# Expert products through four buffers, shared products before the loop, and the guard of a division taken as a minimum

**Trace summary.** One profiled execution on the slowest core, in us unless ns is written; L12 is line 12 of the kernel. 1 busy time (PEld: TensorE's weight loads), 2 busy tenths in 40 slices (PEclk: granted clock), 3 DMA queues, 4 the chain that ended last, 5 costly groups with the idle time before them and its releaser, 6 DMA issues.

```text
span 511.2 us, 5715 instructions
## 1 busy us (share of the span) xinstructions
PE 398.4 (78%) x1629; PEld 253.3 (50%) x1636; DVE 358.2 (70%) x660; ACT 227.8 (45%) x446; POOL 245.5 (48%) x329
## 2 busy tenths in 40 slices
PE   0765897598999978966776259999999999923795
PEld 0544665354665544543455125655666665521453
DVE  5999739999779889757974735755755621128995
ACT  4400155276446545727775302233322223326984
POOL 3114201689798999603300044577686451113642
PEclk9998999799999989997998559999999999975999
DMA  7800000565355434200002169889889988250001
GB/s 233 346 1 0 1 0 6 212 200 171 121 166 177 149 130 166 80 0 1 1 1 83 37 205 401 292 297 345 306 321 356 309 289 293 87 183 3 10 32 42
DMA packets 23262, 77.37 MB, mean 151 GB/s; under 512 B 3424, under 2 KB 7904, under 8 KB 19648
## 3 DMA queue, kind: packets, MB, share of 16 engines
q1 hardware_dynamic: 19936, 69.94, 38.3%
q0 software_dynamic: 2208, 6.03, 3.9%
q10 hardware_dynamic: 1088, 1.05, 0.6%
HBM read 71.76 MB, written 5.24 MB: 151 GB/s over the span
## 4 chain that ended last, share of the span: by engine, by line
PE 50%; DVE 29%; issue 7%; ACT 5%; POOL 5%; DMA 3%; SPq 0%; DVEq 0%; ACTq 0%; POOLq 0%
PE bank L1798 16%; PE bank L1818 9%; PE bank L1611 6%; DVE fw L915 3%; DVE bw L918 3%; DVE hT L1142 2%; DVE fw L990 2%; PE bank L1541 2%; PE bank L1468 2%; PE bank L1809 2%; PE bank L1469 2%; PE bank L1470 2%; PE bank L1682 2%; DVE gl L1426 2%; PE bank L1702 2%
## 5 line engine op out<-in xcount | busy, mean ns | idle before, releaser
L1798 PE MATMUL bank<-gu,xbT 128*128 128x512 f32 x184 | 85.9, 611 | 0.9 <-ACT xbT L772 0.9
L1611 PE MATMUL bank<-hT,w2raw 128*128 128x512 f32 x128 | 69.2, 625 | 9.7 <-DVE hT L1142 9.5
L1339 DVE TENSOR_TENSOR hm<-bank,sl 128x512 f32<-128x512 f32 x23 | 15.9, 689 | 68.8 <-PE bank L1798 37.6
L677 ACT ACTIVATE rl<-bank 128x512 f32<-128x512 f32 x64 | 38.1, 596 | 56.2 <-PE bank L1470 54.9
L1468 PE MATMUL bank<-xlhi,w1hi 128*128 128x512 f32 x64 | 50.0, 781 | 7.1 <-POOL w1lo L432 5.5
L1142 DVE TENSOR_TENSOR hT<-bank,cwb 128x512 f32<-128x512 f32 x64 | 42.3, 661 | 17.2 <-PE bank L1611 13.8
L1798 PEld LDWEIGHTS bank<-gu,xbT 128*128 128x128 f32 x184 | 35.6, 196 | 37.2 <-issue 34.7
L1818 PE MATMUL bank<-dn,hT 128*128 128x256 f32 x184 | 45.2, 388 | 3.5 <-ACT hT L783 0.8
L489 POOL DMA_INDIRECT y_rows<-yb,dest_i x23 | 25.0, 1087 | 41.4 <-ACT yb L789 40.8
L927 DVE RECIPROCAL fw<-fw 128x256 f32<-128x256 f32 x24 | 41.6, 1732 | 0.0
L482 POOL DMA_INDIRECT xb<-cond_rows,row_i x23 | 26.4, 1149 | 28.8 <-PE bank L1784 15.2
(11 more groups left out here) (286 smaller groups left out, 918.7 us busy)
## 6 DMA issues: line engine op xcount, KB each, us to landing
gu<-in_gu SPq DMA_DIRECT2D x23, 1024.0 KB, 7.6
cwb<-cw_rows SPq DMA_DIRECT2D x32, 512.0 KB, 3.7
dn<-in_dn SPq DMA_DIRECT2D x23, 512.0 KB, 4.6
traw<-in_t SPq DMA_DIRECT2D x3, 1024.0 KB, 8.0
w1raw<-in_w SPq DMA_DIRECT2D x8, 256.0 KB, 4.5
w2raw<-in_w SPq DMA_DIRECT2D x8, 256.0 KB, 3.9
kT<-in_kt SPq DMA_DIRECT2D x4, 256.0 KB, 5.4
x<-in_x SPq DMA_DIRECT2D x2, 512.0 KB, 7.6
```

Source lines behind the costliest of these rows:

```text
L677: act.activation(rl[:, u % 3, :], bank[u % 4][:], ACT.Relu).then_inc(sem("r_ready"), 1)
L1611: pe.matmul(bank[4 + s][:], w2raw[:, e // 4 % 2, e % 4, :], hT[:, u % 2, :], start=(e == 0), stop=(e == E0 - 1), skip_group_check=True).th ...
L1798: ins = pe.matmul(bank[2 * (b % 2) + up][:], xbT[:, b % 2, k, :], gu[:, b % RING, k, up * I2:up * I2 + I2], start=(k == 0), stop=(k == KC ...
```

**Old kernel.**

| | before |
|---|---|
| median of three runs | 515.59 us |
| profiled execution | 513.02 us, span 511.2 us |
| TensorE busy | 398.4 us (78%) |
| VectorE busy | 358.2 us (70%) |
| GpSimd busy | 245.5 us (48%) |
| ScalarE busy | 227.8 us (45%) |
| expert loop, first to last multiply | 94.82 to 219.67 us |

**Task.**

```python
# cond: r = x, k = v = side input (4 x 256 x 256), channels independent
decay = exp(-exp(w)) * (0.5 + 0.5 * tf)            # tf: one number per batch
ek = exp(min(k, 30));  ekv = ek * v
nf, df = scan(a = a * decay + (ekv, ek))           # forward over the sequence
nb, db = the same scan, reversed
euk = exp(min(u + k, 30))
num = nf + nb - ekv + euk * v
den = df + db - ek + euk
out = sigmoid(r) * (num / max(den, 1e-8)) * (0.8 + 0.2 * tf)

# first feed-forward, 1024 tokens, 32 experts (8 chosen), latent width 128
cw = routing weights from sigmoid(x @ gate_w.T)    # zero where not chosen
x_lat = x @ fc1_w.T
h = square(relu(einsum('tl,eil->eti', x_lat, w1))) * cw.T[:, :, None]
routed = einsum('eti,eli->tl', h, w2) @ fc2_w.T
shared = square(relu(x @ shared_up_w.T)) @ shared_down_w.T
x = x + shared + routed
```

**Modification.** The multiplied products go to four buffers in `hx` in place of two in `hT`, and `z` is made four units ahead. The shared down products 1 to 3 are issued before the loop, into banks 4, 5 and 6. The two weight maxima and the first block of scans move ahead of the routing, the first two exponentials with them, and four quarters of the loop have a fifth unit. `max(den, 1e-8)` before the reciprocal becomes `min(1/den, 1e8)` in the operation that multiplies by the numerator, and the factor `0.8 + 0.2 tf` moves to `make_cond`. The loads of `w1` are issued one group earlier than those of `w2`, and GpSimd's split of `w1` comes one step earlier.

```diff
 def down_bank(v):
-    return bank[6]
+    return bank[(6, 4, 5, 6)[v]]
...
 for e in range(E0):
+    if e % 4 == 0 and 2 <= e // 4 + 1 < EG:
+        expert_w1(e // 4 + 1)
     if e % 4 == 0 and e >= 8:
-        expert_weights(e // 8, e // 4 % 2)
+        expert_w2(e // 4)
...
-    if part == "den" and n >= NBLK:
-        wkv_max(n)
...
-    if q % 2 and 2 <= q // 2 + 1 < EG:
+    if q % 2 == 0 and 2 <= q // 2 + 1 < EG:
         split_w1(q // 2 + 1)
-    if q in (6, 8):
+    if q in (9, 11):
...
-    if q in (10, 12):
+    if q in (13, 15):
...
 shared_first(1)
+wkv_exp(NBLK, 0)
+wkv_exp(NBLK + 1, 1)
 cond_high(0, (1,))
...
-def gain_max(n, p):
-    wait(dve, sem("sum_den"), n + 1)
-    dve.tensor_scalar(fw[:, p, 1, :], fw[:, p, 1, :], 1e-8, None, ALU.max).then_inc(sem("den_ready"), 1)
...
 def gain_out(n, l, blk, p):
-    dve.scalar_tensor_tensor(out=GT[:, l % 2, blk, :], in0=fw[:, p, 0, :], scalar=col(gf, blk),
-                             in1=fw[:, p, 1, :], op0=ALU.mult, op1=ALU.mult).then_inc(sem("G_ready"), 1)
+    dve.scalar_tensor_tensor(out=GT[:, l % 2, blk, :], in0=fw[:, p, 1, :], scalar=1e8,
+                             in1=fw[:, p, 0, :], op0=ALU.min, op1=ALU.mult).then_inc(sem("G_ready"), 1)
...
 for n in range(NBLK):
     for part in range(4):
         wkv_scan(n, 0, n, n % 2, part)
-        if n and part == 0:
-            first_max(n - 1)
...
 make_cond(0, 3)
+weight_max(0)
 cond_low(0, 1, 0)
 cond_low(0, 1, 1)
+for part in range(4):
+    wkv_scan(NBLK, 1, 0, 0, part)
 xl_low(1)
+weight_max(1)
...
-    wait(dve, sem("y_done"), u - 1)
-    dve.tensor_tensor(hT[:, u % 2, :], bank[u % 4][:], cwb[...], ALU.mult).then_inc(sem("h0_ready"), 1)
+    wait(dve, sem("y_done"), u - 3)
+    dve.tensor_tensor(hx[:, 0, u % 4, :], bank[u % 4][:], cwb[...], ALU.mult).then_inc(sem("h0_ready"), 1)
...
-for q in range(2 * EG):
+for q in range(1, 2 * EG):
     for j in range(4):
         wkv_scan(n, l, blk, p, j)
-        if q and j == 1:
+        if j == 1:
             gain_reciprocal(n - 1, 1 - p)
-        if q:
-            expert_h(4 * q - 4 + j)
+        if q > 1:
+            expert_h(u)
+            u += 1
...
+        if (q, j) in ((1, 0), (1, 3), (2, 1), (2, 3)):
+            add_shared(2 * q - 2 + j // 2)
+    if q in (5, 8, 11, 14):
+        expert_h(u)
+        u += 1
...
 def first_add(n, d, part, last):
-    wait(pe, sem("G_ready" if d == 0 else "den_ready"), n)
+    wait(pe, sem("G_ready" if d == 0 else "rden_ready"), n)
...
+expert_z(3)
 pe.wait_ge(sem("score_ready"), 3)
+shared_down(1)
+shared_down(2)
+pe.wait_ge(sem("sx_done"), 1)
+shared_down(3)
+pe.wait_ge(sem("sx_done"), 3)
 for u in range(UNITS):
-    if u + 3 < UNITS:
-        expert_z(u + 3)
...
-    if u in (18, 26, 34):
-        pe.wait_ge(sem("wscale_ready"), 2)
-        pe.wait_ge(sem("sx_done"), (u - 18) // 8 + 1)
-        shared_down((u - 18) // 8 + 1)
     expert_y(u)
+    if u + 4 < UNITS:
+        expert_z(u + 4)
```

More of the change, by code:

```diff
@@ L44 @@
 UNITS = 2 * E0
+EARLY = NBLK
 ROUND = 12582912.0
@@ L112, in build @@
         ubk = sb("ubk", [P, 4, B, KC])
-        gain = sb("gain", [P, B, KC])
         tfb = sb("tfb", [P, 4, B])
@@ L296, in _, with expert_w1, expert_w2 @@
                 sp.dma_start(dst[:], src).then_inc(sem("qb_in"), 16)
-            def expert_weights(i, o):
-                eg = 2 * i + o
+            def expert_w1(eg):
                 wait(sp, sem("w1_split"), eg - 1)
-                sp.dma_start(w1raw[:, o, :], w1_d[:, eg, :]).then_inc(sem(f"w1_in{o}"), 16)
+                sp.dma_start(w1raw[:, eg % 2, :], w1_d[:, eg, :]).then_inc(sem(f"w1_in{eg % 2}"), 16)
+            def expert_w2(eg):
                 wait(sp, sem("y_done"), 8 * eg - 8)
-                sp.dma_start(w2raw[:, o, :, :], w2_d[:, eg, :, :]).then_inc(sem(f"w2_in{o}"), 16)
-            expert_weights(0, 0)
-            expert_weights(0, 1)
+                sp.dma_start(w2raw[:, eg % 2, :, :], w2_d[:, eg, :, :]).then_inc(sem(f"w2_in{eg % 2}"), 16)
+            for eg in range(2):
+                expert_w1(eg)
+                expert_w2(eg)
             sp.wait_ge(sem("score_ready"), 3)
@@ L396, in wkv_kup @@
             def wkv_kup(n, l, blk):
-                pool.wait_ge(sem("sum_num"), n - 1)
+                if n >= NBLK + 2:
+                    pool.wait_ge(sem("sum_num"), n - 1)
                 pool.tensor_scalar(eu[:, n % 2, 1, :], kT[:, blk, :], ubk[:, l, blk // KC, blk % KC:blk % KC + 1], 30.0, ALU.add, ALU.min
                                    ).then_inc(sem("kup_ready"), 1)
-            def wkv_max(n):
-                pool.wait_ge(sem("sum_den"), n + 1)
-                pool.tensor_scalar(fw[:, n % 2, 1, :], fw[:, n % 2, 1, :], 1e-8, 0.0, ALU.max, ALU.add).then_inc(sem("den_ready"), 1)
             def wkv_sums(n, blk, p):
                 wait_alone("eu_ready", n + 1)
+                if n < NBLK + 2:
+                    pool.wait_ge(sem("sum_num"), n - 1)
                 pool.tensor_tensor(eu[:, p, 0, :], eu[:, p, 1, :], kT[:, blk, :], ALU.mult).then_inc(sem("euv_ready"), 1)
@@ L423, in _ @@
                 pool.tensor_tensor(eu[:, n % 2, 0, :], first_euk(n), kT[:, n, :], ALU.mult).then_inc(sem("euv_ready"), 1)
+            wkv_kup(NBLK, 1, 0)
+            wkv_kup(NBLK + 1, 2, 0)
             route_consts()
@@ L436, in _ @@
             split_w1(1)
-            wkv_kup(NBLK, 1, 0)
-            wkv_kup(NBLK + 1, 2, 0)
             for q in range(2 * EG):
@@ L442, in _ @@
                     wkv_kup(NBLK + q + 2, 1 + q % 2, q // 2 + 1)
-                if q % 2 and 2 <= q // 2 + 1 < EG:
+                if q % 2 == 0 and 2 <= q // 2 + 1 < EG:
                     split_w1(q // 2 + 1)
-                if q in (6, 8):
-                    raw = (q1raw, q2raw)[(q - 6) // 2]
+                if q in (9, 11):
+                    raw = (q1raw, q2raw)[(q - 9) // 2]
                     pool.wait_ge(sem("wscale_ready"), 2)
-                    pool.tensor_scalar(raw[:], raw[:], ws[:, 6 + (q - 6) // 2:7 + (q - 6) // 2], ROUND, ALU.mult, ALU.add
+                    pool.tensor_scalar(raw[:], raw[:], ws[:, 6 + (q - 9) // 2:7 + (q - 9) // 2], ROUND, ALU.mult, ALU.add
                                        ).then_inc(sem("q_round"), 1)
-                if q in (10, 12):
-                    o = (q - 10) // 2
+                if q in (13, 15):
+                    o = (q - 13) // 2
                     pool.wait_ge(sem("q_round"), o + 1)
@@ L688, in _ @@
             load_table(4, ACT.Exp)
-            wkv_exp(NBLK, 0)
             expert_relu(0)
@@ L692, in _ @@
             expert_relu(1)
-            wkv_exp(NBLK + 1, 1)
             for s in range(2):
@@ L696, in _ @@
                 act.activation(cwT()[:, HALF * s:HALF * s + HALF], bank[4 + s][0:E0, :], ACT.Copy).then_inc(sem("score_ready"), 1)
+            wkv_exp(NBLK + 2, 0)
             for u in range(1, UNITS):
@@ L700, in _ @@
                 expert_square(u)
-                if u % 4 == 0 and u // 4 + 1 < 2 * EG:
-                    wkv_exp(NBLK + u // 4 + 1, (u // 4 + 1) % 2)
+                if u % 4 == 0 and u // 4 + 2 < 2 * EG:
+                    wkv_exp(NBLK + u // 4 + 2, u // 4 % 2)
                 if u == UNITS - 3:
@@ L889, in _ @@
                               per_b[:, 2, :, :, :].to_broadcast(lbk), ALU.mult)
-            dve.tensor_copy(ubk[:], ul[:].rearrange("p l (o k) -> p l o k", o=1).to_broadcast(lbk))
-            chain(dve.tensor_copy(gain[:], per_b[:, 3, 0, :, :].to_broadcast([P, B, KC])))
+            chain(dve.tensor_copy(ubk[:], ul[:].rearrange("p l (o k) -> p l o k", o=1).to_broadcast(lbk)))
             decf = dec[:].rearrange("p l b k -> p (l b k)")
             ubf = ubk[:].rearrange("p l b k -> p (l b k)")
-            gf = gain[:].rearrange("p b k -> p (b k)")
             def col(ap, i):
@@ L904, in decay @@
             def decay(n, width):
-                col_n = bank[7][:, n - NBLK:n - NBLK + 1] if n >= NBLK else decf[:, n:n + 1]
+                col_n = bank[7][:, n - NBLK:n - NBLK + 1] if n >= NBLK and n != EARLY else decf[:, n:n + 1]
                 return col_n.to_broadcast([P, width])
@@ L919, in wkv_scan @@
                                            0.0, ALU.add, ALU.mult).then_inc(sem("scan_num" if part == 3 else "scan_den"), 1)
-            def gain_max(n, p):
-                wait(dve, sem("sum_den"), n + 1)
-                dve.tensor_scalar(fw[:, p, 1, :], fw[:, p, 1, :], 1e-8, None, ALU.max).then_inc(sem("den_ready"), 1)
             def gain_reciprocal(n, p):
-                wait(dve, sem("den_ready"), n + 1)
+                dve.wait_ge(sem("sum_den"), n + 1)
                 dve.reciprocal(fw[:, p, 1, :], fw[:, p, 1, :]).then_inc(sem("rden_ready"), 1)
             def gain_out(n, l, blk, p):
-                wait(dve, sem("sum_num"), n + 1)
-                wait(dve, sem("rden_ready"), n + 1)
-                dve.scalar_tensor_tensor(out=GT[:, l % 2, blk, :], in0=fw[:, p, 0, :], scalar=col(gf, blk),
```

(59 more changed lines are left out.)

**Effect.** The edit saved 3.3% of the run time.

The kernel after took 499.2 us (median of four runs, 498.69 to 499.61) against 516.4 us before (515.22 to 518.48): ratio 0.9666, interval 0.9622 to 0.971, so 3.3% faster, about 17 us. The two profiled executions lie at 513.02 and 499.61 us.

What follows compares the result with a forecast made beforehand. The loop was taken as bound by VectorE and TensorE waiting on each other, plus down products; after, a 99 us start, about 100 us of work and 4 of waiting end near 203, gaining 16 to 17: 500 us, range 495 to 508.

Steps and rivals of the forecast that it cites:

- The loop starts at about 99 us and its last multiply comes near 203 us: Expert loop: first expert product 3 to 4 us later, last multiply near 203 instead of 219.67 us, gaining 16 to 17.
- The 4 us of waiting that were added without a source: Expert loop: 4 us of leftover waiting added because VectorE's and TensorE's work were both close to 100 us.
- 10.4 us of down products out of the loop are won, less 3 to 4 us that stick out: Three shared down products leave the expert loop, saving 10.4 us; ahead of it they delay its start 3 to 4 us.
- GpSimd loses its guards and sends no wait on: GpSimd: its guards go and no other engine is held by it; no size was given.
- the rest is each waiting for the other through two buffers: Expert loop before, 124.9 us: beyond TensorE's 100 or VectorE's 115, mutual waiting through two buffers, plus the three down products.
- One group of scans and both maxima go to idle time: VectorE: one scan group and both weight maxima move to earlier idle time, leaving about 100 us of work from 99 us.
- Opening even: Ahead of the loop: some 2 us for exponentials and table loads moved forward, paid back by guards removed from opening scans.
- the two loads that were forecast: ScalarE before the routing scores: two table loads of 1.28 us each, with two exponentials, some 2 us on the path.
- give nothing: Guards removed after the opening lie beside a busy TensorE, so their removal gains no time.
- The way to a slower time, 518 us: VectorE holds the loop; down products (10.4) and table loads (2.6) stick out, only maxima and one scan group won; no separate chance.

**Why the prediction was right in time and wrong in two of its causes.**

The main cause of the measured gain is that two queues of nearly equal length were shortened at once in the expert loop. TensorE's lost three shared down products (3.45 us each), GpSimd's lost a guard of 1.08 us per block and splits `w1` sooner. In the profiled executions the loop took 125.4 us before, 124.0 with only the down products moved, 120.8 with only GpSimd relieved, 111.3 with both, and 107.2 with the whole change: 1.4 and 4.6 us for each alone, 14.1 for both. The medians agree within their noise: 517.8 us against 516.6 beside it with only the down products moved, 508.9 against 517.3 with only GpSimd relieved, 503.5 against 517.3 with both, and 499.2 with the whole change.

For eight units of the loop before, in the traces: TensorE 8 x 1.56 = 12.5 us, 15.9 us where a down product stands among them; VectorE twice 7.21 = 14.4 us; GpSimd, never idle, 16.6 to 16.8 us from one split of `w1` to the one after it (169.89, 186.52 and 203.29 us in the kernel with only the down products moved). In those 16.7 us stand two guards, about 2.2 us, and one operation that quantises a later layer's weights, 1.9 us; with the guards gone and the quantising in its old place the distance is 14.4 to 14.5 us (155.98, 170.48 and 184.90 us in the kernel with both edits), in the kernel after 14.6 us (166.10 to 180.69 us). From the first of the quantising operations on, GpSimd was the longest queue, and the prediction never summed it.

- **The time, 500 us forecast, 499.2 measured.** Inside the range of 495 to 508 us.
- **The loop starts at about 99 us and its last multiply comes near 203 us.** The first product came at 99.6 us and the last two multiplies ran back to back from 202.95 us. The 4 us of waiting that were added without a source came out as well: TensorE waited 3.8 us for multiplies in the loop. The right measure was TensorE's end, though: its last product came 14.3 us sooner, not 16 to 17. Before, the last unit's product started only 1 us behind its multiply; after, with VectorE up to four units ahead, some 3 us.
- **10.4 us of down products out of the loop are won, less 3 to 4 us that stick out.** True only in company. Put back alone into the finished kernel they cost 6.4 us up to the last product, 9.2 by the medians; taken out alone of the old one they gave nothing, because TensorE then waited 14.3 us for GpSimd.
- **"GpSimd loses its guards and sends no wait on."** No wait of TensorE for GpSimd is left in the kernel after, so the words came true. But they stood as a remark that added nothing to the gain, and that is a wrong step: GpSimd's part is worth 6.5 to 8.4 us alone, and undoing it in the finished kernel cost 9.0 us. The wait of 5.5 us for the split `w1` stood in the trace of before. Which share falls to the guard, which to the sooner split and which to the later quantising was not tried.
- **Before, "the rest is each waiting for the other through two buffers."** Wrong. With two buffers in the finished kernel the loop was 106.6 us, with four 107.2. VectorE waited 13.8 us for products in the kernel before; with the down products moved and GpSimd relieved, and still two buffers, 1.7 us. Those waits came from GpSimd and from the down products.
- **One group of scans and both maxima go to idle time.** They did: the first maximum ran at 61.72 us, inside a wait; the second, from 72.45 us, held the first routing step until 74.64 us, 0.25 us after the scores were ready. The loop with them inside, GpSimd relieved and the down products ahead, had VectorE busy 94.83 of 95 us and was 111.3 us long; with them out, a fifth unit in four groups and the rest of the change, 106.6 to 107.2.
- **Opening even.** Right: without the guards the opening ran 2 us sooner up to its last multiply of the condition (61.05 us against 63.02), the exponentials and their table load took that back, and the scores came at 74.00 against 73.95 us, the routing weights at 86.50 against 86.25 us. The timelines of ScalarE and VectorE after show where the 2 us went:

```profile
63.73 1.28 ACT L593 ACT_TABLE_LOAD   x1
65.02 0.72 ACT L593 ACTIVATE eu<-eu 128x256 f32<-128x256 f32 x2
65.65 1.07 ACT L613 ACTIVATE cThi<-bank 128x512 fp32r<-128x512 f32 x2
```

```profile
61.05 0.75 DVE L939 SCALAR_TENSOR_TENSOR cond<-bank,tfb,cond 128x512 f32<-128x512 f32 x1 [0.52 <-PE bank L1477]
...
66.26 1.29 DVE L946 TENSOR_TENSOR cTlo<-bank,cThi 128x512 fp32r<-128x512 f32 x2 [2.26 <-ACT cThi L613]
```

  The copy of the turned condition stands behind the load and the two exponentials; the second of the two loads that were forecast starts at 69.82 us. A load took 1.28 us; the Trainium skill, in "ScalarE: Activation LUTs", section "What ACT_TABLE_LOAD costs", gives about 1283 ns for it, which agrees, and about 1380 ns of drain on top, which this trace doesn't show: the operation before the load ends at 63.71 us, and the exponential starts at 65.02 us, as the load ends. The kernel with those exponentials left behind the routing was not tried.
- **The guards of the last layer's scans, removed behind the loop, "give nothing".** Nothing was seen: the stretch behind the loop took 291.1 us against 290.1.
- **Luck in the sum.** The loop after was added up from its own loads (a start at 99, about 100 us of work, 4 of waiting) and came out, so the wrong reading of the loop before did no harm. The gain of 16 to 17 us is helped by chance: the traces show 13.3, and the rest of the measured 17 lies between the quick profiled execution of before (513.02 us) and its median of 516.4, where no trace shows its place. The clock at the start of the loop (0.76 before, 1.00 after) was in no term.
- **The way to a slower time, 518 us, with VectorE holding the loop and the moved work sticking out whole,** did not come about in the finished kernel; moving the down products alone landed at 517.8 us, but through GpSimd. The 518 was loosely added: 515.6 + 10.4 + 2.6, less 4.85 for the scans and twice 2.2 for the maxima, gives 519.4.

**What to carry to other kernels.**

In a loop shared by several engines, sum each engine's work over the same number of units, the helper engine too, before crediting the removal of work: it is worth only the distance to the next longest queue. A wait of a few us for a helper can be a sign that it is level with the main engine; here it grew from 5.5 to 14.3 us when 10.4 us were taken from that engine. Test extra buffers by themselves: here the waits came from another engine's queue, and two more buffers did not shorten the loop.

**What the runs showed of the hardware.**

TensorE's clock at the entry of a loop is part of the loop's price: after a stretch with 2.03 us of work in 9 the first 10 us ran at a mean granted clock of 0.76 and the products took up to 1193 ns (median 592); with the stretch filled they started at 1.00 and none took over 697 ns. Work moved into a wait can thus pay twice. Long waits inside the loop brought slow products back: up to 1223 ns in the finished kernel with GpSimd's part undone (one wait of 2.8 us, clock 0.98 from 105 to 200 us), and up to 1061 ns in the old kernel with only the down products moved (waits up to 3.7 us, clock 0.96).

The opening ran at differing clocks where its code was the same: 0.90, 0.90, 0.80 and 0.85 from 40 to 75 us in the traces of the kernel after, of that with the down products back, of that with two buffers and of that with GpSimd's part undone. In the one at 0.80 the loop started 3.7 us later than in the kernel after.
